# Half of the head pairs crossed between partition halves, and the steps of the chunk loop reordered

### What is the reference?

```python
    def _L0_attn_ref(hidden_states, Wq, Wk, Wv, Wa, ba, Wb, bb, conv_q_w, ...):
        q = jnp.einsum('btd,cd->bct', hidden_states, Wq)        # k and v alike
        q = jax.nn.silu(_causal_conv(q, conv_q_w, conv_q_b))    # k and v alike
        k = k / jnp.maximum(jnp.linalg.norm(k, axis=-1, keepdims=True), 1e-12)
        alpha = jax.nn.sigmoid(jnp.einsum('btd,hd->bth', hidden_states, Wa) + ba)
        beta = jax.nn.sigmoid(jnp.einsum('btd,hd->bth', hidden_states, Wb) + bb)
        def step(S, xs):
            kt, vt, qt, at, bt = xs
            v_old = jnp.einsum('bhij,bhj->bhi', S, kt)
            upd = vt - at[..., None] * v_old
            dS = upd[..., :, None] * kt[..., None, :]
            S = jnp.clip(at[..., None, None] * S + bt[..., None, None] * dS, -5.0, 5.0)
            ot = jnp.einsum('bhij,bhj->bhi', S, qt)
            return (S, ot)
        ...
        g = jax.nn.silu(jnp.einsum('btd,cd->btc', hidden_states, Wg) + bg)
        return jnp.einsum('btc,dc->btd', y * g, Wo)
    x = x + _L0_attn_ref(xn, ...) + _L0_ffn_ref(xn, ...)
```

### Which lines change?

- For head pairs 4 to 7 the two heads change places in q, k and v (the loads of the weights, taps and biases, and the gate rows, are crossed for them). Six groups of products (key scores, turned keys, turned values, old-state product, state update, and the output's part from the old state) then take their operands from one half of the partitions and write the other half for these pairs. Their loops go over pairs m and m+4 in turn (FOURS). The other groups keep their tiles.
- The banks are laid out anew: the turned keys and values, the output, the old-state product and the state update each get a half of two banks. The gate products move to the two banks of the key scores.
- TensorE's order in a step: the turned keys come one step later, near its beginning; the old-state product comes at the end of the step before; the output's part from the old state becomes a group of its own.
- VectorE's order: the residual comes late in the step, between the two transposes of the inverse in the fourth step of four; the key peaks come behind the first part of the inverse.
- ScalarE's exponential of the decays becomes three operations, two of them crossing halves.

```diff
             for a, name in enumerate("qkv"):
-                sp.dma_start(big["w_qkv"][:, a, :], dram["W%sT" % name]).then_inc(sems["w_in"][a], 16)
+                w_to, w_from = [ap.rearrange("p (h g c) -> p h g c", g=2, c=CK) for ap in (big["w_qkv"][:, a, :], dram["W%sT" % name])]
+                sp.dma_start(w_to[:, 0:HP // 2, :, :], w_from[:, 0:HP // 2, :, :]).then_inc(sems["w_in"][a], 16)
+                for g in range(2):
+                    sp.dma_start(w_to[:, HP // 2:HP, g, :], w_from[:, HP // 2:HP, 1 - g, :]).then_inc(sems["w_in"][a], 16)
...
-        E_BANK, C_BANK, Z_BANK, S_BANK, Y_BANK, D_BANK = 0, 1, 2, 3, 4, 5
+        E_BANK, D_BANK = 0, 5
+        C_AT, Y_AT, Z_AT, S_AT = (1, 0), (1, 256), (3, 0), (3, 256)
+        region = lambda at: PS[:, at[0]:at[0] + 2, at[1]:at[1] + 256]
+        flat2 = lambda ap: ap.rearrange("p (a h) t -> p a (h t)", a=2)
+        cell = lambda at, half, hp: ps[at[0] + hp // 4][head[half], at[1] + hp % 4 * CK:at[1] + hp % 4 * CK + CK]
+        crossed = lambda hp, h: 1 - h if hp >= HP // 2 else h
+        FOURS = [hp for m in range(HP // 2) for hp in (m, m + HP // 2)]
...
+                if f - LATE >= 1:
+                    pe.wait_ge(gate_ready, 4 * ((f - LATE - 2) // B + 1))
+                for hp in FOURS:
                     for h in range(2):
-                        last = mm(ps[6 + hp // 4][head[h], hp % 4 * P:(hp % 4 + 1) * P], kq[head[h], f % 2, hp, 0, :],
+                        last = mm(ps[6 + hp // 4][head[crossed(hp, h)], hp % 4 * P:(hp % 4 + 1) * P], kq[head[h], f % 2, hp, 0, :],
                                   kq[head[h], f % 2, hp, :, :].rearrange("p i t -> p (i t)"), start=True, stop=True)
                 last.then_inc(kq_ps, 1)
 
-            def turn_keys(f, z):
-                if ok(z + 1):
-                    pe.wait_ge(nvc_ready, z + 2)
+            def turn_keys(f, c):
+                if ok(c):
+                    pe.wait_ge(yc_ready, c + 1)
+                if f - LAG + 1 >= 0:
+                    pe.wait_ge(nvc_ready, f - LAG + 2)
                 elif f >= 1:
                     pe.wait_ge(kt_copied, f)
                     pe.wait_ge(km_ready, f)
-                for hp in range(HP):
+                for hp in FOURS:
                     for h in range(2):
-                        last = mm(ps[C_BANK][head[h], hp * CK:(hp + 1) * CK], kq[head[h], f % 2, hp, 0, :], ident[head[h], head[h]],
-                                  start=True, stop=True)
+                        last = mm(cell(C_AT, crossed(hp, h), hp), kq[head[h], f % 2, hp, 0, :], ident[head[h], head[h]], start=True, stop=True)
                 last.then_inc(kt_ps, 1)
 
             def turn_values(z, f):
@@ -882,10 +903,11 @@
                     pe.wait_ge(km_ready, done)
                 if z >= 1:
                     pe.wait_ge(nvc_ready, z)
-                for hp in range(HP):
+                if z >= 3:
+                    pe.wait_ge(yc_ready, z - 2)
+                for hp in FOURS:
                     for h in range(2):
-                        last = mm(ps[C_BANK][head[h], hp * CK:(hp + 1) * CK], v_in[head[h], z % 2, hp, :], ident[head[h], head[h]],
-                                  start=True, stop=True)
+                        last = mm(cell(C_AT, crossed(hp, h), hp), v_in[head[h], z % 2, hp, :], ident[head[h], head[h]], start=True, stop=True)
                 last.then_inc(vt_ps, 1)
...
-                if c == 1:
-                    pe.wait_ge(r_ready, 1)
+                if c >= 1:
+                    pe.wait_ge(w_ready, c)
                 if c >= 2:
-                    pe.wait_ge(w_ready, c - 1)
+                    pe.wait_ge(s_ready, c - 1)
+                for hp in FOURS:
+                    for h in range(2):
+                        last = mm(cell(Z_AT, crossed(hp, h), hp), kg[head[h], c % RING_KG, hp, :], st[head[h], bat(c), hp, :], start=True, stop=True)
+                last.then_inc(z0_ps, 1)
+
+            def chain_w(c):
+                pe.wait_ge(r_ready, c + 1)
+                pe.wait_ge(x12_ready, c + 1)
+                pe.wait_ge(x11_ready, tau(c) + 1)
+                if c >= 1:
+                    pe.wait_ge(s_ready, c)
                 for hp in range(HP):
                     for h in range(2):
-                        last = mm(ps[Z_BANK][head[h], hp * CK:(hp + 1) * CK], kg[head[h], c % RING_KG, hp, :], st[head[h], bat(c), hp, :],
-                                  start=True, stop=True)
-                last.then_inc(z0_ps, 1)
-
-            def chain_w(c):
-                pe.wait_ge(r_ready, min(c + 2, NCH))
-                pe.wait_ge(x12_ready, c + 1)
-                pe.wait_ge(x11_ready, tau(c) + 1)
-                for hp in range(HP):
+                        last = mm(cell(Z_AT, h, hp), xt[head[h], bat(c), hp, :], r[head[h], c % 2, hp, :], start=True, stop=True)
+                last.then_inc(w_ps, 1)
+
+            def chain_y_state(c):
+                pe.wait_ge(kgqg_ready, c + 1)
+                if c >= 1:
+                    pe.wait_ge(yc_ready, c)
+                pe.wait_ge(nvc_ready, min(c + 3, NCH))
+                for hp in FOURS:
                     for h in range(2):
-                        last = mm(ps[Z_BANK][head[h], hp * CK:(hp + 1) * CK], xt[head[h], bat(c), hp, :], r[head[h], c % 2, hp, :],
-                                  start=True, stop=True)
-                last.then_inc(w_ps, 1)
+                        last = mm(cell(Y_AT, crossed(hp, h), hp), st[head[h], bat(c), hp, :], qg[head[h], c % RING, hp, :],
+                                  start=(hp % 4 == 0), stop=False, skip_group_check=True)
+                last.then_inc(ys_ps, 1)
 
             def chain_s(c):
                 pe.wait_ge(w_ready, c + 1)
                 pe.wait_ge(kd_ready, c + 1)
-                if c >= 1:
-                    pe.wait_ge(s_ready, c)
-                if bat(c) == 1:
-                    pe.wait_ge(gate_ready, 4 * (tau(c) + 1))
+                pe.wait_ge(r_ready, min(c + 2, NCH))
+                for hp in FOURS:
+                    for h in range(2):
+                        last = mm(cell(S_AT, crossed(hp, h), hp), kd[head[h], c % RING_KD, hp, :], w[head[h], hp, :], start=True, stop=True)
+                last.then_inc(s_ps, 1)
+
+            def chain_y_new(c):
+                pe.wait_ge(p_ready, c + 1)
+                pe.wait_ge(w_ready, c + 1)
+                pe.wait_ge(ys_ps, c + 1)
                 for hp in range(HP):
                     for h in range(2):
-                        last = mm(ps[S_BANK][head[h], hp * CK:(hp + 1) * CK], kd[head[h], c % RING_KD, hp, :], w[head[h], hp, :],
-                                  start=True, stop=True)
-                last.then_inc(s_ps, 1)
-
-            def chain_y(c):
-                pe.wait_ge(p_ready, c + 1)
-                if c >= 1:
-                    pe.wait_ge(yc_ready, c)
-                for hp in range(HP):
-                    for h in range(2):
-                        o = ps[Y_BANK][head[h], hp * CK:(hp + 1) * CK]
-                        mm(o, st[head[h], bat(c), hp, :], qg[head[h], c % RING, hp, :], start=True, stop=False, skip_group_check=True)
-                    for h in range(2):
-                        o = ps[Y_BANK][head[h], hp * CK:(hp + 1) * CK]
-                        last = mm(o, w[head[h], hp, :], pT[head[h], c % RING, hp, :], start=False, stop=True, skip_group_check=True)
+                        last = mm(cell(Y_AT, h, hp), w[head[h], hp, :], pT[head[h], c % RING, hp, :],
+                                  start=False, stop=(hp % 4 == 3), skip_group_check=True)
                 last.then_inc(y_ps, 1)
 
+            def gates(c, f):
                 t = tau(c)
-                if c >= 1:
-                    pe.wait_ge(yc_ready, c)
-                    pe.wait_ge(s_ready, c)
+                pe.wait_ge(p_ready, min(f + 1, NCH))
+                pe.wait_ge(m_ready, min(f + 1, NCH))
                 for j in range(4):
                     if j >= 2:
                         pe.wait_ge(gate_ready, 4 * t + j - 1)
                     for i in range(2):
                         hp = 2 * j + i
-                        last = mm(ps[(Y_BANK, S_BANK)[j % 2]][:, i * B * CK:(i + 1) * B * CK], wg[:, hp * P:(hp + 1) * P],
+                        last = mm(ps[6 + j % 2][:, i * B * CK:(i + 1) * B * CK], wg[:, hp * P:(hp + 1) * P],
...
-                if ok(z):
-                    chain_z0(z)
                 if ok(f + 1):
                     cum(f + 1)
+                if ok(f - 1):
+                    turn_keys(f - 1, c - 1)
                 if ok(c):
                     double1(c)
                 if ok(f):
@@ -1004,15 +1029,16 @@
                 if ok(c):
                     chain_w(c)
                 if ok(c) and bat(c) == 1:
-                    gates(c)
+                    gates(c, f)
                 if c % 2 == 0 and ok(c - 2):
                     outputs((c - 2) // 2)
                 if ok(c):
```

(122 more changed lines are left out.)

### What does the profiler show before the change?

The page is one execution under the profiler, slowest core; times in us unless marked ns, Lnnn a source line. Parts: engine busy times, 40 slices in busy tenths (PEclk is TensorE's granted clock), DMA queues, the critical chain, the costliest instruction groups (busy, mean ns, idle before and its releaser), DMA issues.

```text
span 1492.6 us, 58127 instructions
## 1 busy us (share of the span) xinstructions
PE 1227.9 (82%) x25554; PEld 1030.9 (69%) x25618; DVE 1189.4 (80%) x1829; ACT 866.4 (58%) x1751; POOL 630.3 (42%) x632
## 2 busy tenths in 40 slices
PE   5775999898855467999899999899899899898781
PEld 3332566565523457889889889889889889888771
DVE  5898989888999389778778778778778778778715
ACT  3465767686755445565565665665665665664430
POOL 3475000000375444545545545555455455554320
PEclk9698999999996678999999999999999999999985
DMA  9353333442568523223233233233233233231100
GB/s 296 72 199 127 144 130 138 148 152 108 186 164 156 123 61 64 64 58 72 56 66 73 51 71 72 50 72 73 49 72 70 53 63 66 64 63 40 29 8 4
DMA packets 250785, 135.39 MB, mean 91 GB/s; under 512 B 213875, under 2 KB 231546, under 8 KB 250496
## 3 DMA queue, kind: packets, MB, share of 16 engines
q1 hardware_dynamic: 244576, 119.65, 30.1%
q0 software_dynamic: 5952, 11.97, 4.3%
HBM read 68.78 MB, written 64.49 MB: 89 GB/s over the span
## 4 chain that ended last, share of the span: by engine, by line
PE 48%; ACT 9%; DVE 5%; issue 4%; another core or an unknown queue 0%; DMA 0%; POOL 0%; POOLq 0%; SPq 0%; ACTq 0%; DVEq 0%
PE PS L861 7%; PE PS L947 5%; PE PS L985 4%; PE PS L961 4%; PE PS L958 4%; PE PS L924 4%; PE PS L846 4%; PE PS L873 4%; ACT gam L1051 3%; PE PS L900 3%; PE PS L908 3%; PE PS L934 2%; PE PS L887 2%; PE PS L974 2%; ACT gate L1117 2%
## 5 line engine op out<-in xcount | busy, mean ns | idle before, releaser
L624 DVE SCALAR_TENSOR_TENSOR conv<-PS,taps,conv 128x1023 f32<-128x1023 f32 (+2 forms) x288 | 363.3, 1280 | 38.6 <-ACT conv L428 31.6
L377 PE MATMUL PS<-xT,w_qkv 128*128 128x512 f32 x384 | 207.2, 668 | 63.4 <-DVE conv L624 50.7
L377 PEld LDWEIGHTS PS<-xT,w_qkv 128*128 128x128 f32 x384 | 74.5, 210 | 151.9 <-DVE conv L624 75.6
L1176 POOL TENSOR_TENSOR nv<-nv,k_norm 128x512 f32<-128x512 f32 x64 | 66.8, 1044 | 231.8 <-ACT nv L1058 231.8
L428 ACT ACTIVATE conv<-PS,taps 128x1024 f32<-128x1024 f32 x96 | 106.5, 1109 | 76.4 <-PE PS L377 75.2
L1225 DVE TENSOR_REDUCE rows_x<-prod 128x2 f32<-128x2 f32 (+18 forms) x304 | 130.9, 430 | 10.4
L1165 POOL TENSOR_TENSOR kg<-kq,gb 128x512 f32<-128x512 f32 x64 | 83.0, 1296 | 131.1 <-PE PS L961 125.0
L1107 ACT ACTIVATE yc<-PS 128x512 f32<-128x512 f32 x64 | 38.2, 597 | 164.1 <-PE PS L961 164.1
L861 PE MATMUL PS<-kq 64*64 64x128 f32 x2048 | 130.8, 279 | 2.0 <-DVE pT L1283 1.9
L438 ACT ACTIVATE act_out<-conv,conv_bias 128x1024 f32<-128x1024 f32 x96 | 110.1, 1146 | 33.8 <-DVE conv L624 30.2
L958 PE MATMUL PS<-qg,st 64*64 64x64 f32 x2048 | 124.6, 220 | 0.0
(11 more groups left out here) (219 smaller groups left out, 3003.1 us busy)
## 6 DMA issues: line engine op xcount, KB each, us to landing
qkv_scratch<-act_out SPq DMA_DIRECT2D x96, 512.0 KB, 2.7
kq<-qkv_scratch SPq DMA_DIRECT2D x128, 256.0 KB, 4.0
v_in<-qkv_scratch SPq DMA_DIRECT2D x64, 256.0 KB, 5.3
moe_in<-zero SPq DMA_DIRECT2D x8, 320.0 KB, 6.3
rows_in<-moe_in POOLq DMA_DIRECT2D x8, 320.0 KB, 4.3
moe_out<-rows_out POOLq DMA_DIRECT2D x8, 320.0 KB, 3.1
res<-in_x SPq DMA_DIRECT2D x8, 256.0 KB, 5.8
w<-in_w SPq DMA_DIRECT2D x1, 2048.0 KB, 11.7
```

The source lines that it names most:

```text
L377: last = mm(ps[2 * (u % 3) + half][:], w[:, a, hp * P:(hp + 1) * P], xT[:, b * T + half * 512:b * T + (half + 1) * 512], start=True, stop= ...
L624: d.scalar_tensor_tensor(out=out, in0=pair_of(u)[:, 0:T - s], scalar=taps[:, hp, a, TAPS - 1 - s:TAPS - s], in1=out, op0=ALU.mult, op1=ALU ...
```

### How fast was the old version?

| | before |
|---|---|
| time, median of 3 (lowest to highest) | 1501.8 us (1500.62 to 1502.36) |
| the profiled execution: time, span | 1494.27 us, 1492.6 us |
| busy, share of the span: TensorE | 1227.9 us, 82% |
| VectorE | 1189.4 us, 80% |
| ScalarE | 866.4 us, 58% |
| GpSimd | 630.3 us, 42% |
| mean granted TensorE clock | 0.936 of full speed |

### Faster or slower?

The edit cost 1.8% of the run time.

The kernel after takes 1526.57 us (median of 4 runs, 1520.81 to 1540.75), the kernel before 1501.45 us (1500.62 to 1502.36): ratio 1.0181, 95% interval 1.0110 to 1.0252. It is slower by 1.8%, and the forecast was 1410 us. All times and ratios here are of fast executions; one of the five of the kernel with the key peaks first (1506.8 us) was in a slower state and is left out. (The part ahead of the streaming stage is thus some 500 us, not some 600.)

A forecast was written before the change was run, and what follows sets the result against it. TensorE was taken to bound the streaming stage; with four tiles VectorE and hand-offs would set a 12.5 us step, saving 1.45 us times 64 steps, 93 us, plus perhaps one or two at the start: 1410 us, range 1368 to 1470 us.

The forecast's parts named there:

- TensorE bounds the stage before: Streaming stage, 700 to 1300 us: TensorE busy 552.7 of 600 us, VectorE 480.0, ScalarE 374.5, at 13.95 us a step.
- Four tiles overlap: Six groups of 64x64 products on TensorE, 6.55 us a step, take nearly half the time on four tiles: 3.3 us less.
- VectorE and the hand-offs take over at 12.5 us a step: Streaming step: TensorE falls to about 10.7 us, below VectorE's 11.2; mean step 12.5 us, 1.45 us saved.
- The granted clock stays: TensorE in the streaming stage: full granted clock stated for the kernel before; no clock change or cost forecast.
- The wider exponential: ScalarE's exponential of 597 ns becomes three operations, about 0.6 us more on the way to the mask, by estimate.
- VectorE needs 11.2 us of a step: Streaming stage: VectorE alone needs 11.2 us of each 13.95 us chunk step, taken as its need after the change too.
- The strongest way to the other side: Streaming stage: crossed tiles do not overlap and 0.6 us of exponential joins each of 64 steps, 1540 us; chance slower 0.12.

### Why was the prediction wrong?

The main cause of the loss: the new order puts VectorE's key peaks behind an inverse part, and the turned values on TensorE must wait for the peaks, because both use the same half of two banks. This closes a loop through both engines: new state, inverse part, key peaks, turned values, solve, output, old-state product, residual, and round again. TensorE idles ahead of the turned values, 1.89 us in a step with an inverse part of 2.4 us in front of the peaks, and VectorE idles 1.70 us of the same step for the old-state product. With the peaks alone moved back in front of the inverse part, the kernel took 1487.6 us instead of 1526.6 and was faster than the kernel before, ratio 0.9914 (0.9881 to 0.9948). That is 39 of the 117 us by which the forecast of 1410 us missed. What holds the other 78 is read from traces alone, at the end of this section.

**TensorE bounds the stage before.** Right: 552.7 of 600 us busy at full clock. The changed kernel with the peaks first, put back on two tiles, is bound by it again, 563.1 us busy.

**Four tiles overlap.** Right, but mis-sized. The forecast was half the time, 3.3 us less a step. The scores take 1.03 us in the chain instead of 1.90, and the products that were at 0.93 us take 0.47 to 0.69 us; 0.87 + 5 x 0.3 is some 2.4 us a step, an estimate from these rows.

**VectorE and the hand-offs take over at 12.5 us a step.** This step failed. It took the 11.2 us that VectorE needs and gave the hand-offs 1.3 us, without following the new order of VectorE against TensorE's. Measured, 600 us hold 41 steps, 14.6 us each (13.95 before). Shorter groups on TensorE shorten a step only where TensorE is what the others wait for; in the loop above VectorE has the turn from the start of the new state to the end of the peaks (3.7 us in the step shown) and again for the residual (0.7 us). With the crossing undone in the new order the kernel took 1521.7 us, as long as with it, although TensorE was busy 83 us longer in 600.

**The granted clock stays.** The prediction gave the clock no term. With the waits the clock between 700 and 1300 us fell from 1.00 to 0.92: behind an idle stretch of 1.9 us, parts of the solve run at 1.2 GHz, 266 ns a product instead of 219, and they stand in the loop. With TensorE kept busy through most of that wait by products that nothing reads, the clock was 0.98 and the kernel took 1510.5 us, 16 us less, still slower than before (ratio 1.0057 to 1.0124). With the peaks moved instead, it rose to 0.95. So the clock is a second cost that hangs on the first.

**The wider exponential.** Forecast 0.6 us a step, measured 0.54 us. What it costs by itself was not tried; with two tiles and the peaks first the kernel still took 1511.2 us against 1499.5, and which of the other moves of the order make up those 12 us stays open.

**VectorE needs 11.2 us of a step.** It needed more, 504.9 us for 41 steps, 12.3 us: among others, its products of two SBUF operands run beside GpSimd's decayed products (kg, qg), 1.15 us for 162 elements that took 0.37 before. The Trainium skill says in SBUF — State Buffer, Who interferes with whom, that a VectorE instruction with two SBUF inputs contends with a GpSimd instruction that reads SBUF; the 1.15 us agree. But this was not what cost most of the time: with the peaks first and GpSimd's products moved as well, VectorE's busy time fell by 29 us and the kernel took 1482.5 us, not told apart from 1487.6.

**The strongest way to the other side** was named as tiles that do not overlap and an exponential that lengthens every step, 1540 us. The side was right in the end, the reason was not.

Why the crossing is worth 24 us with the peaks first, and not some 2.4 us in each of 64 steps, is read from the traces and was not tested by an edit. Part of it are hand-offs: between 700 and 1300 us, with the peaks first, TensorE waits 42.7 us for ScalarE's results ahead of three groups, and 19.9 us for VectorE's residual, which still comes late in the step (us in all, times, longest):

```profile
PE PS L977 <- DVE r L1303: 19.9, 12, 4.3
...
PE PS L967 <- ACT nv L1087: 16.0, 11, 1.6
...
PE PS L930 <- ACT gt L1094: 14.6, 24, 1.1
...
PE PS L957 <- ACT xt L1102: 12.1, 10, 1.4
```

With the peaks late the wait for the residual was 10.7 us. Putting the residual back as well was not tried. The other part: on four tiles TensorE stops inside groups, where no semaphore stands. In the timeline with the peaks first:

```profile
869.24 0.24 PE L957 MATMUL PS<-r,xt 64*64 64x64 f32 x1
870.79 1.97 PE L957 MATMUL PS<-r,xt 64*64 64x64 f32 x31 [1.31 <-issue]
```

and its instruction queue (packets, MB, share):

```profile
q8 instruction: 205, 3.36, 1.0%
```

From 780 to 960 us there are 18 such stops, 11.0 us in all, and the matmuls recorded between two of them are 125 or 126, 251 or 252, or 376 to 377 in most cases. TensorE's 25,618 matmuls over 205 packets are 125 a packet. In the same stretch the kernel before and both two-tile kernels have no stop of this kind. The packets' times in the trace bind the stops to them: with the peaks first, each of the 47 stops over 0.2 us between 700 and 1300 us, 31.5 us in all, ends 1.24 to 1.59 us after a packet of this queue has ended, and the packets come 4.7 us apart. So TensorE uses up its instructions faster than their packets come; what the kernel would take without the stops stays open. The Trainium skill says in Runtime: NRT & Kernel Launch, Instruction fetch mechanics, that an engine's instructions are refilled in blocks of 16 KiB, 256 instructions, while it runs, at a cost that is mostly hidden. The block agrees (3.36 MB over 205 packets is 16.4 KB); that the cost is hidden holds here on two tiles and not on four.

### What carries over to other kernels?

Before counting what a faster engine saves, follow one turn of the new loop by hand, from engine to engine in the order in which each will issue: work that an engine does while nobody waits is free, and the same work moved in front of a result that another engine needs is in every turn. A tiny reduction that frees a bank belongs right behind what it reads, ahead of long work. Give the new waits a price in clock as well: here TensorE's granted clock fell from 1.00 to 0.92 with them, and its half-rate parts stood in the loop. And where an engine of many small instructions gets faster, look for stops inside its groups.

### What was not expected of the hardware?

- Products of 64x64 on four crossed tiles take 1.03 us for 32 of 128 columns where two tiles take 1.90, and 0.47 to 0.69 us for 32 of 64 columns where two tiles take 0.93.
- At that rate TensorE stops within groups, with the peaks first 31.5 us in 600 and up to 1.31 us at once from 780 to 960 us, mostly at distances of about 125 matmuls or multiples of that, and goes on 1.24 to 1.59 us after a packet of instructions has ended. On two tiles such stops are 0.4 us in 600 or none, in the kernel before 1.3 us.
- A VectorE product of 162 elements that starts beside a GpSimd product of 512 takes 1.15 us instead of 0.37.
